# Layer 2's grouped-query attention on eight cores: a pipeline of positions that flows on across sequences, twelve positions to a step

## The edit

Positions now count on across sequences. A step has 12 positions; the turned scores of a unit stand 16 positions behind its scores, its value products 19 behind, whichever step that falls into. The exponentials get a ring of 4 buffers instead of 3. The maxima of a sequence and their transpose move to position 0 of the next step; the other turns (projections, masks, output) get new positions, the output product moves one step later, and there are 7 steps instead of 6. VectorE's three sums over the weights of the next feed-forward part move from step 1 to step 0 (positions 3, 9, 11), the making of its integer weights to positions 1 to 6 of step 4. Filler products (keep_busy) stand at the 19 positions from the last score to the last value product; before they stood at all 34 positions of the last two steps. The load of sequence n+2 is issued ahead of the rows of maxima of n, and GpSimd's sum over partitions stands ahead of its loop. The value products are as before, in float32.

```diff
--- before.py
+++ after.py
@@ -2724,10 +2724,10 @@
     NB = k.NB
     A_SCALE, O_SCALE, M_UNIT = 2.0 ** 5, 2.0 ** 8, 2.0 ** 10
     TERMS = ((0, 0), (0, 1), (1, 0))
-    U, LATE, PV_LATE = 12, 3, 5
-    POSITIONS = U + PV_LATE
+    U, PR = 12, 4
+    LATE, PV_LATE = U + 4, U + 7
+    STEPS = NB + 3
     QB, VW, LIVE = HK * G // 2, DQ + 1, 3
-    KINDS = ("x", "q0", "q1", "q2", "q3", "o", "k", "v", "mask", "full", "y", "max")
     with Phase(k, "gqa") as ph:
         Wq, Wk, Wv, Wo, Bq, Bk, keep, lng, lnb, Bv, gbo = k.ahead["gqa"].values()
         w_loaded, NW = k.ahead_loaded["gqa"], 16 * len(k.ahead["gqa"])
@@ -2752,7 +2752,7 @@
         mbT, F, FT = many("mbT", LIVE, [P, 3 * P], BF16), many("F", 2, [P, SC]), many("FT", LIVE, [P, SC * P])
         nx, nm, nmT = many("nx", 2, [P, 2 * HQ]), ph.sb("nm", [P, 4 * HQ], F16), ph.sb("nmT", [2 * HQ, SC * P], F16)
         exps = spare(1, F32)[0]
-        PT = [exps[:, i * 512:(i + 1) * 512] for i in range(3)]
+        PT = [exps[:, i * 512:(i + 1) * 512] for i in range(PR)]
         on, y, yp = ph.sb("on", [P, SC * D]), ph.sb("y", [P, SC * D]), [ph.sb(f"yT_{part}", [P, DH * S], F16) for part in ("high", "low")]
         rinv, st, mv, rs = ph.sb("rinv", [P, SC * HQ]), ph.sb("st", [P, SC * 6]), ph.sb("mv", [P, SC * 2]), ph.sb("rs", [P, SC])
         ps_s = [ph.ps(f"ps_s{i}", [P, 512]) for i in range(2)]
@@ -2778,13 +2778,21 @@
             "stat_done")
 
         on_ = lambda n: 0 <= n < NB
-        slots = {}
-        for step in range(-1, NB + 2):
-            for kind in KINDS:
-                n = step - 2 if kind in "oy" else step if kind == "max" else step + 1
-                if on_(n):
-                    slots[kind, n] = len(slots)
+        AHEAD_KINDS = ("x", "q0", "q1", "q2", "q3", "k", "v", "mask", "full")
+        TURNS = {0: (("max", -1),), 1: (("y", -3), ("x", 1)), 4: (("q0", 1),), 5: (("q1", 1),), 6: (("q2", 1),), 7: (("q3", 1),),
+                 8: (("k", 1),), 9: (("v", 1),), 10: (("mask", 1), ("o", -2)), 11: (("full", 1),)}
+        slots = {(kind, 0): at for at, kind in enumerate(AHEAD_KINDS)}
+        for step in range(STEPS):
+            for p in range(U):
+                for kind, off in TURNS.get(p, ()):
+                    if on_(step + off):
+                        slots[kind, step + off] = len(slots)
         users = list(slots)
+
+        def unit_at(step, p, late):
+
+            at = step * U + p - late
+            return divmod(at, U) if 0 <= at < NB * U else None
 
         def freed(kind, n):
 
@@ -2823,9 +2831,9 @@
                 load(0)
                 load(1)
                 for n in range(NB):
-                    rows(n)
                     if n + 2 < NB:
                         load(n + 2)
+                    rows(n)
 
             @block.tensor
             def _(pe):
@@ -2969,7 +2977,7 @@
                                  both, start=True, stop=False, skip_group_check=True)
                     (h, w), at = divmod(u, 3), n * U + u
                     pe.wait_ge(p_ready, at + 1)
-                    p = PT[at % 3]
+                    p = PT[at % PR]
                     for b in range(4):
                         if w < 2:
                             g, c, chunk = 2 * w + b // 2, b % 2, 0
@@ -2992,38 +3000,25 @@
                 turn_mask(0)
                 turn_full(0)
                 pe.wait_ge(w_step, 7)
-                for step in range(0, NB + 2):
-                    a, b, c, d = step + 1, step, step - 1, step - 2
-                    for p in range(POSITIONS):
-                        if on_(b) and p < U:
-                            scores(b, p)
-                        if step >= NB:
+                turns = {"max": turn_max, "y": output, "x": turn_x, "k": project_k, "v": project_v, "mask": turn_mask, "o": turn_o,
+                         "full": turn_full}
+                for step in range(STEPS):
+                    for p in range(U):
+                        if on_(step):
+                            scores(step, p)
+                        elif step * U + p < NB * U + PV_LATE:
                             wait(pe, max_ready, NB * U)
                             keep_busy(k, ps_s[p % 2][:, :], 1)
-                        if on_(c) and 0 <= p - LATE < U:
-                            scores_turned(c, p - LATE)
-                        if on_(c) and p >= PV_LATE:
-                            values(c, p - PV_LATE)
-                        if on_(a):
-                            if p == 1:
-                                turn_x(a)
-                            if 3 <= p < 7:
-                                project_q(a, p - 3)
-                        if on_(d) and p == 7:
-                            turn_o(d)
-                        if on_(a):
-                            if p == 8:
-                                project_k(a)
-                            if p == 9:
-                                project_v(a)
-                            if p == 10:
-                                turn_mask(a)
-                            if p == 11:
-                                turn_full(a)
-                        if on_(d) and p == 11:
-                            output(d)
-                        if on_(b) and p == 13:
-                            turn_max(b)
+                        if unit_at(step, p, LATE):
+                            scores_turned(*unit_at(step, p, LATE))
+                        if unit_at(step, p, PV_LATE):
+                            values(*unit_at(step, p, PV_LATE))
+                        for kind, off in TURNS.get(p, ()):
+                            if on_(step + off):
+                                if kind[0] == "q":
+                                    project_q(step + off, int(kind[1]))
+                                else:
+                                    turns[kind](step + off)
 
             @block.scalar
             def _(act):
@@ -3061,8 +3056,8 @@
                 def exponential(n, u):
                     at = n * U + u
                     act.wait_ge(t_scored, at + 1)
-                    wait(act, summed, at + 1 - 3)
-                    s_.activation(PT[at % 3][:, :], ps_t[at % 2][:, :], ACT.Exp, scale=DQ ** -0.5 / A_SCALE ** 2).then_inc(p_ready, 1)
+                    wait(act, summed, at + 1 - PR)
+                    s_.activation(PT[at % PR][:, :], ps_t[at % 2][:, :], ACT.Exp, scale=DQ ** -0.5 / A_SCALE ** 2).then_inc(p_ready, 1)
 
                 act.wait_ge(w_loaded, NW)
                 for part, whole in ((Wqp, Wq), (Wkp, Wk), (Wvp, Wv)):
@@ -3076,27 +3071,26 @@
                 kept_k(0)
                 mask(0)
                 full(0)
-                for step in range(0, NB + 2):
-                    a, c, d = step + 1, step - 1, step - 2
-                    for p in range(POSITIONS):
-                        if on_(c) and 0 <= p - LATE < U:
-                            exponential(c, p - LATE)
+                for step in range(STEPS):
+                    a, d = step + 1, step - 2
+                    for p in range(U):
+                        if unit_at(step, p, LATE):
+                            exponential(*unit_at(step, p, LATE))
                         if on_(a):
                             if p == 1:
                                 wait(act, q_done, 4 * a)
                                 high(xp[0], bank("x", a), x_turned, a + 1, xh_ready)
-                            if 3 <= p < 7:
-                                kept_q(a, p - 3)
-                        if on_(d) and p == 7:
-                            wait(act, out_done, d)
-                            high(yp[0], bank("o", d), o_turned, d + 1, yh_ready)
-                        if on_(a):
+                            if 4 <= p < 8:
+                                kept_q(a, p - 4)
                             if p == 8:
                                 kept_k(a)
                             if p == 10:
                                 mask(a)
-                            if p == 11:
-                                full(a)
+                        if on_(d) and p == 10:
+                            wait(act, out_done, d)
+                            high(yp[0], bank("o", d), o_turned, d + 1, yh_ready)
+                        if on_(a) and p == 11:
+                            full(a)
 
             @block.vector
             def _(dve):
@@ -3279,49 +3273,49 @@
                 dve.wait_ge(gbo_done, 1)
                 vv.scalar_tensor_tensor(out=gbo[:, :], in0=ps_t[0][:, 0:D], scalar=k.gates[:, gate:gate + 1], in1=gbo[:, :],
                                         op0=ALU.mult, op1=ALU.add).then_inc(w_step, 1)
-                for step in range(0, NB + 2):
-                    a, b, c, d = step + 1, step, step - 1, step - 2
-                    for p in range(POSITIONS):
-                        if on_(b) and p < U:
+                for step in range(STEPS):
+                    a, b, c, d, e = step + 1, step, step - 1, step - 2, step - 3
```

(78 more changed lines are left out.)

## The computation

```python
def _L2_xattn_ref(query, key, value, adj, Wq, bq, Wk, bk, Wv, bv, Wo, bo, ln_g, ln_b):
    q = query @ Wq.T + bq
    k = key @ Wk.T + bk
    v = value @ Wv.T + bv
    ...
    sim = jnp.einsum('bghnd,bhsd->bghns', q, k)
    causal = jnp.tril(jnp.ones((n, n), bool))
    mask = causal[None, None, None, :, :] & (adj != 0)[:, None, None, :, :]
    sim = jnp.where(mask, sim, neg)
    attn = jax.nn.softmax(sim, axis=-1)
    out = jnp.einsum('bghns,bhsd->bghnd', attn, v)
    out = out.transpose(0, 3, 2, 1, 4).reshape(b, n, E)
    mu = out.mean(-1, keepdims=True)
    var = jnp.mean(jnp.square(out - mu), -1, keepdims=True)
    out = (out - mu) / jnp.sqrt(var + LN_EPS) * ln_g + ln_b
    return out @ Wo.T + bo
...
x = x + jnp.tanh(g_xattn[2]) * _L2_xattn_ref(_layernorm(x, axis=-1), ctx_1024, ctx_1024, mask_BxSxS2_ik1, ...)
```

## Baseline

| | us |
|---|---|
| time, median of 3 | 1679.83 (1671.77 to 1807.25) |
| the profiled execution | 1668.8 |
| its span, slowest core | 1667.1 |
| TensorE busy | 1422.5 (85%) |
| VectorE busy | 1262.2 (76%) |
| ScalarE busy | 934.3 (56%) |
| GpSimd busy | 502.3 (30%) |
| the attention of layer 2, first score to last residual | about 1292 to 1443 |

### Its profile

How to read it: one execution, slowest core, us unless ns; L and a number is a source line. 1 busy time by engine, 2 the same in 40 slices (tenths; PEclk the granted TensorE clock), 3 DMA queues, 4 the chain that set the end, 5 groups by cost and what they waited for, 6 DMA issues and landing times. The chain is left out here.

```text
span 1667.1 us, 26717 instructions; the slowest of 8 cores (1655.5 to 1667.1 us)
## 1 busy us (share of the span) xinstructions
PE 1422.5 (85%) x9608; PEld 941.4 (56%) x9608; DVE 1262.2 (76%) x2289; ACT 934.3 (56%) x1483; POOL 502.3 (30%) x634
## 2 busy tenths in 40 slices
PE   7888797999999699959987489996977899775698
PEld 5677675455444244448874268784434687444455
DVE  4888887799799979967767558886997866575643
ACT  4666674777578768886824533444853342365321
POOL 4766762000000000015543047775463001004000
PEclk9999998999999899979999789997998898998799
DMA  6532121333355456688958869992600000000000
GB/s 192 159 109 70 58 77 47 144 152 127 126 173 185 161 176 191 188 276 277 296 185 274 233 147 184 196 204 63 213 1 26 14 15 2 0 1 26 1 1 26
DMA packets 105987, 208.15 MB, mean 125 GB/s; under 512 B 13184, under 2 KB 50944, under 8 KB 104832
## 3 DMA queue, kind: packets, MB, share of 16 engines
q1 hardware_dynamic: 105856, 206.44, 42.6%
HBM read 132.94 MB, written 73.40 MB: 124 GB/s over the span
## 5 line engine op out<-in xcount | busy, mean ns | idle before, releaser
L1104 PE MATMUL q4b_ps_u<-X,wuT_high 128*128 128x512 f16 x384 | 115.6, 383 | 4.6 <-PEq L72 2.4
L1104 PE MATMUL q4c_ps_u<-X,wuT_high 128*128 128x512 f16 x384 | 114.2, 379 | 1.0 <-PEq L72 1.0
L1104 PE MATMUL q4a_ps_g<-X,wgT_high 128*128 128x512 f16 x384 | 114.7, 380 | 0.0
L2237 ACT ACTIVATE mlstm_E<-mlstm_ps_a 128x512 f32<-128x512 f32 x96 | 57.2, 596 | 35.2 <-PE mlstm_ps_a L2172 19.8
L319 PE MATMUL att_ps_o<-uq 128*128 128x256 f16 x384 | 52.1, 290 | 28.3 <-issue 28.3
L1104 PE MATMUL q4b_ps_u<-X,wuT_low 128*128 128x512 f16 x192 | 73.4, 383 | 0.0
L1104 PE MATMUL q4a_ps_g<-X,wgT_low 128*128 128x512 f16 x192 | 72.9, 379 | 0.0
L1104 PE MATMUL q4c_ps_u<-X,wuT_low 128*128 128x512 f16 x192 | 72.8, 379 | 0.0
L1696 PE MATMUL q4d_ps_d<-wdT_high,q4d_o 128*128 128x256 f16 x384 | 66.6, 279 | 6.5 <-DVE q4d_o L1631 6.5
L1596 POOL TENSOR_TENSOR q4d_vp<-q4d_ctx,q4d_vmean 128x256 f32<-128x256 f32 x64 | 48.7, 785 | 64.7 <-DMA values<-q4d_vp 38.5
L1104 PEld LDWEIGHTS q4b_ps_u<-X,wuT_high 128*128 128x128 f16 x384 | 36.1, 98 | 55.9 <-DVE umax L1359 11.9
(11 more groups left out here) (717 smaller groups left out, 4552.7 us busy)
## 6 DMA issues: line engine op xcount, KB each, us to landing
memory_keys<-ctx_parts SPq DMA_DIRECT2D x64, 256.0 KB, 5.4
units<-q4a_gate SPq DMA_DIRECT2D x24, 512.0 KB, 2.7
q4b_gate<-units SPq DMA_DIRECT2D x24, 512.0 KB, 4.2
units<-q4b_gate SPq DMA_DIRECT2D x24, 512.0 KB, 4.9
q4c_prod<-units SPq DMA_DIRECT2D x24, 512.0 KB, 4.3
units<-q4c_prod SPq DMA_DIRECT2D x24, 512.0 KB, 5.2
q4d_o<-units SPq DMA_DIRECT2D x24, 512.0 KB, 6.7
values<-q4d_vp SPq DMA_DIRECT2D x32, 260.0 KB, 4.3
```

Source lines behind the costliest of these rows:

```text
L1104: mm = nc.tensor.matmul(out[:, b * TB:(b + 1) * TB], weights[:, h * H0 + j * P:h * H0 + (j + 1) * P], xp[:, (part * DH + h) * TB:(part * D ...
L2237: s_.activation(E[at % ERING][:, :], ps_a[at % 2][:, :], ACT.Exp).then_inc(e_ready, 1)
```

## On the chip

The kernel now needs 0.89% more time.

The kernel with the change took 1695.92 us (median of 12 executions, 1679.67 to 1828.85), the kernel before 1673.3 us in as many on the same chips; the ratio is 1.0089, 95% interval 1.0051 to 1.0127. So the change made the kernel slower by about 15 us, where 1678 us and a small gain had been forecast.

A forecast was written before the change was run, and what follows sets the result against it. TensorE was taken to bound most of layer 2's attention, with a VectorE, ScalarE and GpSimd chain bounding the tail. Terms -3 + 2 - 1 = -2 us took 1679.8 to 1678 us, 8 times in 10 between 1668 and 1686 us.

The forecast's parts named there:

- A new order of the same products can return only idle time: Layer 2 attention: TensorE bounds most of it, so reordering returns only idle time, 5.7 us in first step, 3.1 in middle.
- Idle time was to shrink by 3 us: Middle of layer 2's attention: no wait for turned maxima and half the other waits gone, together about -3 us.
- half of the other waits of the middle: TensorE's waits in the middle besides that for the maxima: half may go, counted within the -3 us.
- the forecast gain of 2 us: Whole change to layer 2's attention: -3 + 2 - 1 = -2 us.
- These positions are not timed slots, nothing waits there unless an engine does: Positions without scores at the end of each step: they cost no time themselves; the only product that disappears is filler.
- The chain behind the last value product: Tail through VectorE, ScalarE and GpSimd: operations and order stay, so 0 us; fillers dropped there return about nothing.
- Its way to the other side, 1688 us: Sums hold back all first-step scores (+6.8 us, not +2) and missing fillers lower the clock, next stage's start +3 us.
- The first step: Three weight sums of 2.3 us each move in; VectorE then needs some 26 us there: +2 us.
- the second step was to gain 1 us: Second step: VectorE gets 6.8 us back, but TensorE bounds the step, so only 1 us is counted.
- the forecast +1: First and second steps together, from moving the weight sums: +2 us in the first, -1 us in the second.
- Turning the maxima no longer makes TensorE wait: Middle of layer 2's attention: TensorE's 1.7 us wait at the turning of maxima disappears, part of the -3 us.

## Afterwards

### Why the prediction was wrong

**The main cause.** The change put the last value product of one sequence directly ahead of the first of the next. Both use the same PSUM sums, so TensorE has to wait until VectorE has read them, and the integer weights that VectorE makes ahead of that reading lengthen the wait to 2.0 us between the last two sequences (0.6 us with the integer weights moved behind it). After this pause TensorE's granted clock was 0.50 (1.2 GHz) on seven of eight cores, while the engine was busy all the time, and the tail from the last row maximum to the last value product took 43.7 to 50.7 us in place of 31. With 12 filler products in the pause and nothing else changed, the tail took 34.2 us at full clock on all eight cores and the kernel was level with the one before (ratio 1.0012, 0.9985 to 1.0038). A wait of 2.2 to 2.5 us put into the kernel before, at the same place, stretched its tail to 45.3 us on all eight cores and made it 0.8% slower (ratio 1.0077, 1.0049 to 1.0104). Why the clock did not fall on the eighth core stays open.

**"A new order of the same products can return only idle time."** This step failed. The prediction counted the waits that exist in the profile of before and asked which the new order removes. It did not ask which waits the five removed positions had been hiding. They were the time in which VectorE read the head sums. The new wait costs little by itself: three waits, 4.6 us in all. The clock turned one of them into a loss of 10 to 17 us (tails of 43.7 to 50.7 us against 33.8 us on the one core whose clock did not fall).

**Idle time was to shrink by 3 us.** This step failed too. The prediction let the wait for the turned maxima and half of the other waits of the middle go, the half without a reason. Between the first and the last row maximum the idle time of TensorE grew instead, on core 0 from 8.6 us (105.71 less 97.12) to 13.1 us (104.37 less 91.24). The rows, before and after, give the window in us, then busy time and instructions of PE, PEld, DVE, ACT and POOL, the granted clock, and the share and GB/s of DMA:

```profile
1291.99:1397.70 105.71, 97.12 (x753) 76.39 (x753) 71.82 (x152) 40.39 (x74) 4.64 (x7) 0.91 0.04 11
1291.09:1395.46 104.37, 91.24 (x735) 71.99 (x734) 71.74 (x151) 39.40 (x73) 4.74 (x7) 0.94 0.02 7
```

This stretch is 1.3 us shorter all the same, and 1.2 to 2.7 us on seven of the eight cores. That looks like the forecast gain of 2 us, but it is luck, because TensorE was busy 5.9 us less there, and the sum has no term for that. Two causes are seen. The clock was at its lower level for 12.6 us in place of 19.3. And 16 of the 384 value products moved behind the last row maximum, into the tail. The line of their weight loads before (core 3) makes that about 2.1 us, an estimate (16/384 of 50.9):

```profile
L2978 PEld LDWEIGHTS gqa_ps_o<-gqa_va,X 128*128 128x128 f32 x384 | 50.9, 197 | 5.6
```

So the tail is longer than the 31.0 to 31.2 us of before even where the clock holds: 33.8 us on core 4, 34.2 us with the pause filled. The gain of the forecast is not there without the fall either. With the pause filled, the time from the first row maximum to the last residual was 149.2 to 149.4 us on seven cores (151.9 on one), against 146.6 to 147.6 us in the kernel before.

**"These positions are not timed slots, nothing waits there unless an engine does."** True of the kernel before and no argument for the change, since the space between two users of one buffer is a slot too, for the engine that empties it. The same positions had another use. In the kernel before the clock also fell there, to 0.50 at about 1410 us, and was back 3 us later. On its core 3:

```profile
core 3: us, PE busy (x) PEld busy (x) DVE busy (x) ACT busy (x) POOL busy (x), PEclk, DMA share, GB/s
1411.20:1413.00 1.80, 1.80 (x6) 0.59 (x4) 1.66 (x7) 0.78 (x2) 1.22 (x2) 0.50 0.00 0
1413.00:1432.00 19.00, 19.00 (x148) 16.10 (x147) 11.15 (x14) 6.98 (x12) 1.62 (x3) 1.00 0.01 1
```

There TensorE ran fillers and turned scores alone, without value products. With the change the value products begin at once, and the clock stayed low for some 20 us on five cores and past the end of the tail on cores 2 and 7. Whether it is the value products that kept the clock low is argued from these rows and not shown. The run meant to test it, with two fillers to a position, shortened the pause to 0.7 us at the same time and settled nothing.

**The chain behind the last value product: "0 us".** It took 1.0 us more (10.6 to 10.7 us to the last residual in place of 9.6 to 9.7), with the change as with the pause filled. All its instructions up to the output product keep their times, and the output product starts 7.8 to 8.0 us behind the last value product in both kernels. But it took 2.7 us at a granted clock of 0.50, where before it took 1.6 to 1.9 us and the clock came back during it. In the kernel before with the added wait, two of eight cores had the low clock all through this product, and there the stretch was 10.6 us as well (9.4 to 9.6 us on the other six). The prediction put the chain at nothing because its operations and their order stay, and left out the clock that one of them runs at. Its way to the other side, 1688 us, did name a falling clock, for the dropped fillers and with 3 us at the start of the next stage; that stage kept its length (56.3 us from its first product to its last on core 7, before and after). With the dropped fillers put back on top of the filled pause the stretch stayed at 10.6 us, but only 7 of them then stood ahead of the output product, where the kernel before has 12. So what dropping them cost is not settled.

**The first step.** The prediction gave the three sums over the next stage's weights, 2.3 us each on VectorE, +2 us there. The step went from 20.0 to 24.0 us, and with the sums taken out of it again it took 18.4 us, so their cost in the step was mis-sized: 5.6 us. The prediction counted VectorE's total work against the step's length, but scores alternate between two PSUM banks, and a block of 2.3 us on VectorE stops them (waits for row maxima in the first step 1.8 us before and 4.2 us after on core 0, the longest 2.6). The other side was mis-sized as well: the second step was to gain 1 us without the sums, and with them it takes 4.0 us more (29.4 against 25.4). The two errors nearly cancel, +1.6 us for both steps against the forecast +1.

**"Turning the maxima no longer makes TensorE wait."** It does, 3.0 us once on core 0 as on core 7, in place of 1.1 and 1.7 us in the kernel before. The third of those weight sums stands on VectorE directly ahead of the maxima of the first sequence (core 7):

```profile
1316.69 2.27 DVE L3226 TENSOR_REDUCE gqa_part<-raw_L_wd 128x1 f32<-128x2048 f32 x1
1318.88 0.17 DVE L3170 TENSOR_SCALAR gqa_nx<-gqa_nx 128x32 f32<-128x32 f32 x1
```

With the sums out of the first step this wait was 0.9 us.

**The sum of what was measured**, on core 7 from the first normalisation to the last product of the next stage: 231.3 us before, 247.5 us after. Scores -2.7, tail +18.3, to the last residual +1.2, the start -0.6: +16.2 us. That is about what the kernel lost. The span of this core grew by more, from 1662.3 to 1688.2 us; the rest lies outside this stage, 6.5 us of it ahead of the stage, where the change alters nothing and where the cores of one execution differ by as much (before, they reach this stage at 1262.5 to 1272.6 us). The time is that of the slowest of eight cores, and where a long stretch of low clock meets a late core it sets the time: the spans of the cores lie between 1661.3 and 1688.2 us after the change, and between 1655.5 and 1667.1 us before. The forecast also started 6.5 us too high, from 1679.8 us, the median of three executions, where that of twelve is 1673.3 us.

**Busy at the low clock.** On core 7 TensorE was busy 32.5 of 32.5 us behind the pause, at a granted clock of 0.50 throughout. The Trainium skill says in "TensorE: Matmul & The Clock Gate", section "What's actually happening", that "the default state is throttled, and activity releases the throttle". This case's trace agrees as to the fall behind a pause (2.0 us of waiting, then 0.50), and differs as to the release: an engine that the profile shows busy for 32.5 of 32.5 us stayed throttled.

### What to carry to other kernels

When a schedule is made denser, list for every buffer the distance between its last use and its next first use, before and after. A gap that held "nothing" may be where another engine empties the buffer. A pause of 2 us is to be judged by what follows it: here the value products behind it ran at 1.2 GHz for 20 us and more, and a dozen filler products in the wait were the cure. Where two versions differ in a stretch, compare the granted clock of its instructions before blaming their place: here one output product took 1.8 us in one kernel and 2.7 us in the other, and started at the same time. On many cores look at each core's granted clock by stretch, since the slowest core sets the time and the fall does not strike all alike.

### What the runs showed of the hardware that was not expected

- The same pause on the same instructions did not always have the same end: after 2.0 us the clock fell on seven cores and stayed at 1.00 on one; with the change, a pause of 2.2 us earlier on (at about 1357 us on core 0), amid scores and projections, left the clock at 1.00 on seven cores. On core 2 the granted clock was 0.68 in the 16 us behind it, and the scores took 109.2 us there against 104.3 to 104.6 us on the others.
- With 12 fillers in the later pause, the earlier one was followed by a low clock on one core of eight, and with two fillers to a position on three of eight, though neither kernel differs from the one with the change up to there.
- The same output product took 1.5 to 1.9 us where the clock came back by its start or during it, and 2.7 us where it was 0.50 throughout. All eight cores have the longer time with the change, and two of eight in the kernel before with the added wait.
- Busy time at the low clock looks like full use. From filler to filler a position took 1.46 us at 2.4 GHz and 2.80 us at 1.2 GHz, with TensorE busy throughout in both.
- One wait of 2.2 to 2.5 us in the kernel before cost 14 us of tail, and the tails of all eight cores lie within 0.1 us of each other.
